# Moving part of a counting round from VectorE to ScalarE, and reordering ScalarE's queue around it

## The chip, the cores and the metric

One core of a Trainium2 chip runs one program. The metric is the device time of one execution in microseconds; the time before is the median of three runs, 6377.33 us (6376.1 to 6380.69). A profile of one execution of the kernel before stands beside it. Engines are named as in the profile: PE is TensorE (PEld its weight loads), DVE is VectorE, ACT is ScalarE, POOL is GpSimd, SP is SyncE.

## The reference

The kernel computes one block of a vision transformer over 64 images of 196 tokens and 192 features: a patch embedding with two layer norms, an attention in which each query keeps only its largest 78 of 196 scores, and a mixture of 8 experts of which 2 are used for each token. The part that matters here is the attention:

```
top_k = max(1, int(SPARSITY * tgt_len))                  # int(0.4 * 196) = 78
kth = jax.lax.top_k(attn_weights, top_k)[0][..., -1:]
sparse_weights = jnp.where(attn_weights >= kth, attn_weights, min_val)
attn = jax.nn.softmax(sparse_weights.astype(jnp.float32), axis=-1)
out = jnp.einsum('bhqk,bhkd->bqhd', attn, v)
```

There are 64 images, 12 heads and 196 queries, so 150,528 rows of 196 scores, and each needs its 78th largest score.

## The kernel before

**Tiling.** Two images form a pair; there are 32 pairs. The 24 heads of a pair form three head groups of 8 heads, called g = 0, 1, 2 here and in the code. The 8 x 196 score rows of a head group lie in 13 tiles of 121 rows (116 in the last), which are handled two at a time in 7 slots (`SLOTS`). The first three pairs and the last ones are written out, the others run in a hardware loop. When all pairs are done, the expert stage follows; the change does not touch it.

**What VectorE does for a head group.** It guesses a threshold for each row, counts how many scores lie at or above it, corrects the guess, and repeats. `first_guess` sets the first guess from the row's mean and its eighth largest score. Round one is counted by ScalarE alone: `signs_of(..., 1, 0)` (L1125) takes the sign of guess minus score over all 13 tiles and sums it, and VectorE turns the sums into counts (`counted`, L710). `next_guess` (L726 to L750) is a run of some 11 to 16 small operations on 121x13 elements; it ends with a predicated copy (L750). Round two is counted by VectorE itself, 13 tiles of `counts` (L719), followed by `next_guess`. Round three is shared: VectorE counts tiles 0 to 7, ScalarE tiles 8 to 12 (`SIGN_FROM` is 8). Then VectorE runs `smallest_kept` (L761, L768, L774: three operations for each tile) and `threshold`, waits until ScalarE's exponentials are there (`e_ok`), takes the `maxima` (L686) and the first guess of the next head group, and multiplies the exponentials of this one by the kept-or-not mask (`masks`, L830). In g = 1 VectorE also runs `gate_top` (L845) ahead of the maxima; it needs ScalarE's copy of the router's logits (L1208). In g = 2 it runs the statistics of the second layer norm for the next pair and `gate_mix`, which ends with `chosen` (L865).

**What the other engines do around it.** Each engine has its own program, in a fixed order written by hand, and engines meet at semaphores only. For a head group, at slot j = 0:

- POOL scales the masked exponentials E by the reciprocal row sums (`norm_p`, L551), and then forms the masked queries of the next head group (`q_masked`, L542), as soon as ScalarE has copied q and k (`prep`, L1082 and L1083). In g = 2 it runs the layer norm of the next pair instead (L529 to L537).
- PE transposes E in seven steps (`p_transposes`, L1345) into two PSUM buffers, so that step 2 waits until ScalarE has copied step 0 away. Behind them in PE's order stand P times V (`p_values`, L1358); in g = 0 the output projection (`project`, L1371 and L1372); in g = 2 the row numbers for the router (`rows`, L1390 to L1394), the transposes of the next pair's tokens (`transposes`, L1283) and its values and queries (L1315 to L1297); and then the scores of the next head group (`scores`, L1330).
- ACT takes its work in this order: the values and the queries and keys of the next head group (`values` L1091, `prep`; in g = 0 and 1), the seven copies of the transposed P out of PSUM (`pt_copy`, L1136), the five signs of round three (`signs_of(..., 2, SIGN_FROM)`), the 13 exponentials of this head group (`exps`, L1112), the copy of P times V (L1184), what the tokens of the next pair and the router need, and the seven copies of the next head group's scores S (`s_copy`, L1102), for which the maxima on VectorE wait. In g = 0 and 1 it then runs half of the next pair's patch embedding, and within it the 13 signs of round one.

Two semaphores tie the rounds: VectorE raises `guess_ok` when a guess is ready, ScalarE raises `cnt_ok` when its sums are. Before, each is raised twice for a head group.

Of the kernel before, what the change touches and what calls it, by code (L numbers as in the profile page):

```python
# [23 lines left out]
GROUPS = 3  # L24
ROWS = GH * TOK
TILES = 13
# [3 lines left out]
SIGN_FROM = 8  # L30
# [34 lines left out]
def rows_of(t):  # L65
    return min(TR, ROWS - t * TR)
# [23 lines left out]
def vit_kernel(nc, x, tok_W, tok_b, ln1_w, ln1_b, ln2_w, ln2_b, W_qkv, b_qkv, W_proj, b_proj,  # L90
# [12 lines left out]
    with ExitStack() as ctx:  # L103
# [6 lines left out]
        def sem(name):  # L110
            return ctx.enter_context(nc.semaphore(name))
# [172 lines left out]
        guess_ok, cnt_ok, rsB_ok = sem("guess_ok"), sem("cnt_ok"), sem("rsB_ok")  # L284
# [5 lines left out]
        def has(kk, g, j, d=0):  # L290

            return 0 <= PS * kk + SLOTS * g + j + d < PS * PAIRS
# [4 lines left out]
        def pair_ok(kk):  # L297
            return 0 <= kk < PAIRS
# [342 lines left out]
        def _(dve):  # L641
            chain = Count()

            def tick(ins):
                ins.then_inc(dve_c, 1)
                return chain.add()

            def need(v):
                if v:
                    dve.wait_ge(dve_c, v)  # L650
# [55 lines left out]

            def counted(k, g, nth, t0):

                dve.wait_ge(cnt_ok, 2 * (GROUPS * k + g) + nth)
                return tick(dve.tensor_scalar(cur[:, 1, t0:TILES], bal[:, t0:TILES], -0.5, TOK / 2, ALU.mult, ALU.add))  # L710

            def counts(g, v, tiles):

                need(v)
                for t in range(tiles):
                    R = rows_of(t)
                    if t > 1:
                        need(v - 1)
                    v = tick(dve.tensor_scalar(junk[0:R, t % 2, :], S[0:R, g, t, 0:TOK], cur[0:R, 0, t:t + 1], None, ALU.is_ge,  # L719
                                               ALU.add, accum_out=cur[0:R, 1, t:t + 1]))  # L720
                return v
# [161 lines left out]
            last, kept = [0], [0]  # L883
# [4 lines left out]
            def slot(k, kk, g, j):  # L888
                if g == 0 and j == 0 and kk > 0:
                    last[0] = 0  # L890
                if has(kk, g, j):
                    if j == 0:
                        last[0] = next_guess(counted(k, g, 1, 0), True)
                        if g == 2 and pair_ok(kk + 1):
                            dve.wait_ge(yb_ok, k + 2)
                            ln(h0, st2, mv2, ln2_stats)
                        last[0] = next_guess(counts(g, last[0], TILES), False)
                        need(last[0])
                        dve.sem_inc(guess_ok, 1)  # L899
                    elif j == 1:  # L900
                        counts(g, last[0], SIGN_FROM)
                        last[0] = next_guess(counted(k, g, 2, SIGN_FROM), False)
                    elif j == 3:
                        last[0] = smallest_kept(g, last[0])
                    elif j == 4:
                        last[0] = threshold(last[0])
                    elif j == 5:

                        dve.wait_ge(e_ok, GROUPS * k + g + 1)
                        kept[0] = last[0]  # L910
                        if has(kk, g, 0, SLOTS):
                            for i in range(SLOTS):
                                last[0] = maxima(*following(k, g), i)
                            last[0] = first_guess(following(k, g)[1], last[0])
                    elif j == 6:
                        repair(k, g, kept[0])
                        masks(g)
                if g == 0 and j == 3 and pair_ok(kk - 1):
                    dve.wait_ge(r1_ok, k)
                    ln(att, stA, mvA, lnA_stats)  # L920
                if g == 0 and j == 1 and pair_ok(kk + 1):
                    ln1(k + 1)
                if g == 1 and j == 4 and pair_ok(kk - 1):
                    gate_top(k - 1)
                if g == 2 and j == 0 and pair_ok(kk - 1):
                    gate_mix(k - 1)
                if g == 2 and j == 3 and pair_ok(kk - 1):
                    place(k - 1, kk - 1)

            schedule(dve, slot, chain, dve_c)  # L930

            def one(ins):
# [111 lines left out]
        def _(act):  # L1044
# [35 lines left out]
            def prep(k, g):  # L1080
                bank = ma_take()
                act.activation(qk[:, 0, 0:TOK], bank[:, 0:TOK], ACT.Copy)  # L1082
                act.activation(qk[:, 1, 0:TOK], bank[:, TOK:2 * TOK], ACT.Copy,  # L1083
                               accum_out=qk[:, 1, TOK:TOK + 1]).then_inc(qk_ok, 1)
# [31 lines left out]

            def signs_of(k, g, nth, t0):

                act.wait_ge(guess_ok, 2 * (GROUPS * k + g) + nth)
                v = []  # L1120
                for t in range(t0, TILES):
                    R = rows_of(t)
                    if len(v) > 1:
                        act.wait_ge(act_c, v[-2])
                    act.activation(signs[0:R, t % 2, :], S[0:R, g, t, 0:TOK], ACT.Sign, bias=cur[0:R, 0, t:t + 1],  # L1125
                                   scale=-1.0, accum_out=bal[0:R, t:t + 1]).then_inc(act_c, 1)
                    v.append(chain.add())
                act.wait_ge(act_c, v[-1])
                act.sem_inc(cnt_ok, 1)
# [35 lines left out]
            def slot(k, kk, g, j):  # L1165
                if g == 0 and j == 0:
                    taken[0] = 0
                if j == 0:
                    if g == 2 and pair_ok(kk - 1):
                        act.wait_ge(dm_ok, k)  # L1170
                        act.activation(e2[:], dm[:], ACT.Exp).then_inc(e2_ok, 1)
                    if g < 2 and has(kk, g, 0, SLOTS):
                        values((g + 1) % GROUPS)
                        prep(k, g)
                    if has(kk, g, 0, -SLOTS):
                        for i in range(SLOTS):
                            pt_copy(k, g, i)
                    if has(kk, g, 0):
                        signs_of(k, g, 2, SIGN_FROM)
                    if has(kk, g, 0):  # L1180
                        exps(k, g)
                if j == 1 and has(kk, g, 0, -SLOTS):
                    bank = ma_take()
                    act.activation(ot[:, (g - 1) % GROUPS, :], bank[:, 0:TOK], ACT.Copy).then_inc(ot_ok, 1)  # L1184
                    if g == 0:
                        if kk - 1 > 0:
                            act.wait_ge(lnA_stats, k - 1)
                            act.wait_ge(h1_ok, k - 1)
                        for i in range(2):
                            bank = ma_take()  # L1190
                            act.activation(att[:, 2 * i:2 * i + 2, :],
                                           bank[0:BT, 0:2 * EMB].rearrange("p (b e) -> p b e", e=EMB),
                                           ACT.Copy).then_inc(att_ok, 1)
                if j == 1 and g == 2 and pair_ok(kk - 1):
                    bank = ma_take()
                    act.activation(posf[:], bank[0:BT, 0:(NB + 1) * EX].rearrange("p (b e) -> p b e", e=EX),
                                   ACT.Copy).then_inc(rows_ok, 1)
                if j == 1 and g == 2 and pair_ok(kk + 1):
                    transposed(h0tA, h0tB, h0t_ok)
                    values(0)  # L1200
                    prep(k, g)
                if j == 1 and has(kk, g, 0, SLOTS):
                    for i in range(SLOTS):
                        s_copy(*following(k, g), i)
                if g == 1 and j == 1 and pair_ok(kk - 1):
                    transposed(h1tA, h1tB, h1t_ok)
                    bank = ma_take()
                    act.activation(lg[:], bank[0:BT, 0:NB * EX].rearrange("p (b e) -> p b e", e=EX),  # L1208
                                   ACT.Copy).then_inc(lg_ok, 1)
                if j == 2 and g == 1 and pair_ok(kk + 1):  # L1210
                    tok1(k + 1, (1,), lambda: group_end(k, kk, g))
                if g == 0 and j == 2 and pair_ok(kk + 1):
                    tok1(k + 1, (0,), lambda: group_end(k, kk, g))
                if j == 6 and has(kk, g, j) and (g == 2 or not pair_ok(kk + 1)):
                    group_end(k, kk, g)
# [328 lines left out]
```

## Time and profile before

| what | value |
|---|---|
| median of 3 runs | 6377.33 us (6376.1 to 6380.69) |
| profiled execution, span of the trace | 6368.9 us |
| DVE busy | 4608.8 us, 72% of the span |
| ACT busy | 2655.6 us, 42% |
| PE busy (PEld) | 3830.9 us, 60% (3182.2 us, 50%) |
| POOL busy | 2003.8 us, 31% |
| L719, VectorE's counts | 2016 tiles, 695.3 us, 412 ns each |
| L1125, ScalarE's signs | 1728 tiles, 766.0 us, 444 ns each |

The profile gives no time of its execution other than the span, which lies 8.4 us under the median of the runs. The page cuts the span into 40 slices. In slices 2 to 27 (the attention and what runs with it) DVE is shown at 8 or 9 tenths, while PE shows 5 to 6, ACT mostly 4 to 5 and POOL 2 to 4; in slices 30 to 37 (the experts) PE is at 7 to 9 and the others are low. The count of L719 divides by the 96 head groups into 21 tiles for each: 13 of round two and 8 of round three.

### The profile page before, as it was taken

What the parts mean: (1) busy time and instruction counts of PE and PEld (TensorE: products, weight loads), DVE (VectorE), ACT (ScalarE), POOL (GpSimd) and SP (SyncE); (2) the same over time, 40 slices, a digit from 0 to 9 for tenths busy, and PEclk for the clock granted to TensorE, in tenths of its full rate; (3) what the DMA queues carried; (4) which work ended last, traced back from release to release, by engine and by line L of the source; (5) the groups of instructions that cost most, each with busy time, mean ns of one, the idle gap of its engine ahead of it and who ended that gap; (6) DMA issues with size and microseconds to landing.
All of it is one profiled execution on the core that took longest, in us unless ns stands there. A gap on an engine that the chain in (4) does not pass through costs nothing.

```text
span 6368.9 us, 93494 instructions
## 1 busy us (share of the span) xinstructions
PE 3830.9 (60%) x20888; PEld 3182.2 (50%) x20888; DVE 4608.8 (72%) x22223; ACT 2655.6 (42%) x8351; POOL 2003.8 (31%) x2842
## 2 busy tenths in 40 slices
PE   3666556656565655565556656655557999999300
PEld 3445445545453544454435444444436888888300
DVE  4999999999998999999989999988882111111233
ACT  3555555555454454555545554544441222222111
POOL 3333333333433343333333333422330000000477
PEclk7667666766666666667666666666668999999655
DMA  2111111111111111111111111110001211111233
GB/s 26 11 21 18 15 14 14 16 14 14 20 15 14 14 18 14 14 16 14 14 14 14 18 18 14 17 14 10 6 10 57 64 58 53 53 53 54 70 95 91
DMA packets 733214, 174.19 MB, mean 27 GB/s; under 512 B 625564, under 2 KB 716022, under 8 KB 732896
## 3 DMA queue, kind: packets, MB, share of 16 engines
q1 hardware_dynamic: 707296, 131.24, 11.3%
q0 software_dynamic: 25600, 40.17, 2.4%
q14 instruction: 296, 2.42, 0.1%
q8 instruction: 22, 0.36, 0.0%
HBM read 110.34 MB, written 60.95 MB: 27 GB/s over the span
## 4 chain that ended last, share of the span: by engine, by line
DVE 59%; PE 21%; issue 8%; POOL 5%; DMA 2%; DVEq 2%; SPq 1%; ACT 1%; another core or an unknown queue 0%; POOLq 0%; ACTq 0%
DVE junk L719 10%; DVE E L830 8%; PE psM L1426 6%; DVE work L768 6%; DVE work L761 5%; DVE low L774 4%; DVE top L686 3%; POOL yg L615 3%; DVE cur L750 3%; PE psT L1416 2%; PE psT L1417 2%; PE psS L1330 2%; DVE st L664 2%; PE psX L1417 2%; PE psX L1416 2%
## 5 line engine op out<-in xcount | busy, mean ns | idle before, releaser
L1125 ACT ACTIVATE signs<-S,cur 121x196 bf16<-121x196 f32 (+1 forms) x1728 | 766.0, 444 | 1111.9 <-DVEq L899 810.5
L551 POOL TENSOR_SCALAR E<-E,rinv 121x196 f32<-121x196 f32 (+1 forms) x1248 | 572.1, 473 | 1345.3 <-DVE rinv L838 1343.6
L1330 PE MATMUL psS<-qk,qm 128*121 128x197 f32 (+1 forms) x2496 | 670.7, 436 | 485.7 <-ACT S L1102 357.3
L1330 PEld LDWEIGHTS psS<-qk,qm 128*121 128x121 f32 (+1 forms) x2496 | 585.2, 252 | 583.7 <-ACT S L1102 403.1
L1345 PE MATMUL psT<-ident,E 121*98 121x121 f32 (+1 forms) x2496 | 456.2, 334 | 452.8 <-POOL E L551 343.1
L719 DVE TENSOR_SCALAR_CACHE_REDUCE junk<-S,cur 121x196 bf16<-121x196 f32 (+1 forms) x2016 | 695.3, 412 | 13.3 <-DVE cur L750 10.9
L615 POOL DMA_INDIRECT yg<-moe_out,slot_c x256 | 253.7, 991 | 1224.4 <-DMA moe_out<-my 1139.8
L830 DVE SCALAR_TENSOR_TENSOR E<-S,kth,E 121x196 f32<-121x196 f32 (+1 forms) x1248 | 557.7, 485 | 92.8 <-DVE cur L701 47.3
L1345 PEld LDWEIGHTS psT<-ident,E 121*98 121x98 f32 (+1 forms) x2496 | 320.2, 157 | 583.6 <-POOL E L551 322.9
L768 DVE SCALAR_TENSOR_TENSOR work<-work,S 121x196 f32<-121x196 f32 (+1 forms) x1248 | 590.3, 473 | 0.0
L1426 PE MATMUL psM<-w,mh 128*128 128x192 f32 x2544 | 535.3, 333 | 1.6
L1102 ACT ACTIVATE S<-psS 121x394 f32<-121x394 f32 (+1 forms) x672 | 309.2, 474 | 439.6 <-PE psS L1330 437.4
L761 DVE TENSOR_SCALAR_CACHE_REDUCE work<-S,cur 121x196 f32<-121x196 f32 (+1 forms) x1248 | 490.7, 399 | 2.3
L1426 PEld LDWEIGHTS psM<-w,mh 128*128 128x128 f32 x2544 | 449.5, 192 | 65.3 <-issue 33.8
L1112 ACT ACTIVATE E<-S,nb 121x196 f32<-121x196 f32 (+1 forms) x1248 | 445.8, 444 | 22.7 <-ACT signs L1125 22.6
L1136 ACT ACTIVATE Pt<-psT 98x484 f32<-98x484 f32 (+1 forms) x672 | 347.1, 552 | 230.1 <-PE psT L1345 225.9
L542 POOL TENSOR_TENSOR qm<-qk,hmask 128x1568 f32<-128x1568 f32 x96 | 268.7, 2799 | 549.6 <-ACT qk L1083 534.4
L774 DVE MAX8 low<-work 121x8 f32<-121x196 f32 (+1 forms) x1248 | 434.0, 354 | 0.0
L1274 PE MATMUL psM<-w_tok,xT 128*98 128x192 f32 x1536 | 417.1, 454 | 16.6 <-ACT xT L1066 16.2
L979 DVE COPY mxA<-psT 128x256 f32<-128x256 f32 x106 | 45.0, 424 | 519.4 <-PE psT L1405 519.4
L988 DVE TENSOR_TENSOR my<-psM,b_bc 128x192 f32<-128x192 f32 x212 | 65.9, 352 | 463.3 <-PE psM L1426 463.3
L1274 PEld LDWEIGHTS psM<-w_tok,xT 128*98 128x98 f32 x1536 | 367.0, 245 | 54.1 <-ACT xT L1066 21.2
(247 smaller groups left out, 8801.1 us busy)
## 6 DMA issues: line engine op xcount, KB each, us to landing
xt<-in_x_dram SPq DMA_DIRECT2D x384, 98.0 KB
xin<-moe_in SPq DMA_DIRECT2D x106, 192.0 KB, 2.4
moe_out<-my SPq DMA_DIRECT2D x106, 192.0 KB, 2.0
moe_res<-h SPq DMA_DIRECT2D x32, 294.0 KB
res<-moe_res SPq DMA_DIRECT2D x32, 294.0 KB
out_dram<-res SPq DMA_DIRECT2D x128, 73.5 KB
w<-in_L_ffn_W_dram SPq DMA_DIRECT2D x16, 576.0 KB
w1A<-in_L_ffn_W_dram SPq DMA_DIRECT2D x16, 384.0 KB
```

Source lines behind the costliest of these rows:

```text
L551: ins = pool.tensor_scalar(E[0:R, t, :], E[0:R, t, :], rinv[0:R, t:t + 1], 1.0, ALU.mult, ALU.mult)
L719: v = tick(dve.tensor_scalar(junk[0:R, t % 2, :], S[0:R, g, t, 0:TOK], cur[0:R, 0, t:t + 1], None, ALU.is_ge, ALU.add, accum_out=cur[0:R, ...
L761: at[t] = tick(dve.tensor_scalar(work[0:R, t % 4, :], S[0:R, g, t, 0:TOK], cur[0:R, 0, t:t + 1], None, ALU.is_lt, ALU.add, accum_out=below ...
L768: at[u] = tick(dve.scalar_tensor_tensor(out=w, in0=w, scalar=-BIG, in1=S[0:R, g, u, 0:TOK], op0=ALU.mult, op1=ALU.subtract))
L774: at[u] = tick(dve.max(low8[0:R, u, :], work[0:R, u % 4, :]))
L830: v[j] = tick(dve.scalar_tensor_tensor(out=E[0:R, t, :], in0=S[0:R, g, t, 0:TOK], scalar=kth[0:R, t:t + 1], in1=E[0:R, t, :], op0=ALU.is_g ...
L1112: ins = act.activation(E[0:R, t, :], S[0:R, g, t, 0:TOK], ACT.Exp, bias=nb[0:R, t:t + 1], scale=SCALE)
L1125: act.activation(signs[0:R, t % 2, :], S[0:R, g, t, 0:TOK], ACT.Sign, bias=cur[0:R, 0, t:t + 1], scale=-1.0, accum_out=bal[0:R, t:t + 1]). ...
L1274: ins = pe.matmul(bank[0:BT, b * EMB:(b + 1) * EMB], xT[:, c, b * BT:(b + 1) * BT], w_tok[:, CH * (c % 2) + c // 2, :], start=(c == 0), st ...
L1330: ins = pe.matmul(psS[jj % 2][0:R, i, :], qm[:].rearrange("p h n -> p (h n)")[:, t * TR:t * TR + R], qk[:, 1, :], start=True, stop=True)
L1345: ins = pe.transpose(psP[j % 2][0:BT, i, f, 0:R], E[0:R, t, f * BT:(f + 1) * BT], ident[0:R, 0:R])
L1426: ins = pe.matmul(psY[b][:, 0:EMB], mh[:, c % 2, b * 128:(b + 1) * 128], w2[:, q, c, :], start=(c == 0), stop=(c == HC - 1))
```

## The change

Round two is now shared as round three was: VectorE counts tiles 0 to 7 and ScalarE takes the signs of tiles 8 to 12. So `guess_ok` and `cnt_ok` are raised three times for a head group. On ScalarE the five signs of round two stand first in slot 0; then come the exponential for the router (g = 2), the values, queries and keys (g = 0 and 1); then the five signs of round three, which now stand ahead of the seven copies of the transposed P; and then the exponentials. The order of the other engines is as before.

```diff
             def counted(k, g, nth, t0):
-                dve.wait_ge(cnt_ok, 2 * (GROUPS * k + g) + nth)
+                dve.wait_ge(cnt_ok, 3 * (GROUPS * k + g) + nth)
...
                     if j == 0:
                         last[0] = next_guess(counted(k, g, 1, 0), True)
+                        need(last[0])
+                        dve.sem_inc(guess_ok, 1)
                         if g == 2 and pair_ok(kk + 1):
                             dve.wait_ge(yb_ok, k + 2)
                             ln(h0, st2, mv2, ln2_stats)
-                        last[0] = next_guess(counts(g, last[0], TILES), False)
+                        counts(g, last[0], SIGN_FROM)
+                        last[0] = next_guess(counted(k, g, 2, SIGN_FROM), False)
                         need(last[0])
                         dve.sem_inc(guess_ok, 1)
                     elif j == 1:
                         counts(g, last[0], SIGN_FROM)
-                        last[0] = next_guess(counted(k, g, 2, SIGN_FROM), False)
+                        last[0] = next_guess(counted(k, g, 3, SIGN_FROM), False)
...
             def signs_of(k, g, nth, t0):
-                act.wait_ge(guess_ok, 2 * (GROUPS * k + g) + nth)
+                act.wait_ge(guess_ok, 3 * (GROUPS * k + g) + nth)
...
                 if j == 0:
+                    if has(kk, g, 0):
+                        signs_of(k, g, 2, SIGN_FROM)
                     if g == 2 and pair_ok(kk - 1):
                         act.wait_ge(dm_ok, k)
                         act.activation(e2[:], dm[:], ACT.Exp).then_inc(e2_ok, 1)
                     if g < 2 and has(kk, g, 0, SLOTS):
                         values((g + 1) % GROUPS)
                         prep(k, g)
+                    if has(kk, g, 0):
+                        signs_of(k, g, 3, SIGN_FROM)
                     if has(kk, g, 0, -SLOTS):
                         for i in range(SLOTS):
                             pt_copy(k, g, i)
-                    if has(kk, g, 0):
-                        signs_of(k, g, 2, SIGN_FROM)
                     if has(kk, g, 0):
                         exps(k, g)
```

## Rows read from the trace of the kernel before

**Rows 1.** The page, part 1: busy time, share of the span, instructions of each engine.
```profile
PE 3830.9 (60%) x20888; PEld 3182.2 (50%) x20888; DVE 4608.8 (72%) x22223; ACT 2655.6 (42%) x8351; POOL 2003.8 (31%) x2842
```

**Rows 2.** The page, part 4: the chain that ended last, by engine.
```profile
DVE 59%; PE 21%; issue 8%; POOL 5%; DMA 2%; DVEq 2%; SPq 1%; ACT 1%; another core or an unknown queue 0%; POOLq 0%; ACTq 0%
```

**Rows 3.** Waits of VectorE, 1000 to 4000 us: total, times, longest.
```profile
DVE top L686 <- ACT S L1102: 1.9, 12, 0.2
```

**Rows 4.** Timeline of VectorE, g = 1: start, duration (us), operation, idle before it.
```profile
2008.96 2.75 DVE L750 COPY_PREDICATED cur<-move,new 121x13 f32<-121x13 int32 x1
2011.76 0.42 DVE L719 TENSOR_SCALAR_CACHE_REDUCE junk<-S,cur 121x196 bf16<-121x196 f32 x1
...
2015.81 0.41 DVE L719 TENSOR_SCALAR_CACHE_REDUCE junk<-S,cur 116x196 bf16<-116x196 f32 x1
...
2018.22 0.18 DVE L750 COPY_PREDICATED cur<-move,new 121x13 f32<-121x13 int32 x1
...
2021.28 0.16 DVE L710 TENSOR_SCALAR cur<-bal 121x5 f32<-121x5 f32 x1
...
2036.75 0.37 DVE L845 MAX8 lg<-lg 98x8 f32<-98x8 f32 x4
```

**Rows 5.** Timeline of ScalarE, g = 1.
```profile
2018.49 0.46 ACT L1125 ACTIVATE signs<-S,cur 121x196 bf16<-121x196 f32 x1 [8.44 <-DVEq L899]
...
2021.06 4.65 ACT L1112 ACTIVATE E<-S,nb 121x196 f32<-121x196 f32 x13 [0.24 <-ACT signs L1125]
...
2034.96 0.20 ACT L1208 ACTIVATE lg<-psM 98x32 f32<-98x32 f32 x1 [1.66 <-PE psM L1381]
```

**Rows 6.** Timeline of GpSimd, g = 1 and g = 2.
```profile
2008.88 2.80 POOL L542 TENSOR_TENSOR qm<-qk,hmask 128x1568 f32<-128x1568 f32 x1
...
2060.73 1.80 POOL L537 TENSOR_TENSOR h<-h,ln2b_bc 98x768 f32<-98x768 f32 x1
```

**Rows 7.** Timeline of VectorE, the start of g = 0.
```profile
2101.68 3.18 DVE L710 TENSOR_SCALAR cur<-bal 121x13 f32<-121x13 f32 x1 [2.93 <-issue]
```

**Rows 8.** Timeline of ScalarE, g = 0.
```profile
2098.06 0.56 ACT L1091 ACTIVATE vz<-psM 98x64 f32<-98x64 f32 x4 [0.59 <-ACT signs L1125]
...
2099.01 1.11 ACT L1136 ACTIVATE Pt<-psT 98x484 f32<-98x484 f32 x2
...
2102.59 1.53 ACT L1136 ACTIVATE Pt<-psT 98x484 f32<-98x484 f32 x3 [0.39 <-PE psT L1345]
...
2143.74 0.46 ACT L1125 ACTIVATE signs<-S,cur 121x196 bf16<-121x196 f32 x1 [4.51 <-DVEq L704]
```

**Rows 9.** Timeline of VectorE, g = 2.
```profile
2063.98 0.18 DVE L750 COPY_PREDICATED cur<-move,new 121x13 f32<-121x13 int32 x1
...
2087.13 3.53 DVE L686 MAX8 top<-S 121x8 f32<-121x196 f32 x13 [0.16 <-ACT S L1102]
```

**Rows 10.** Timeline of ScalarE, the end of g = 2.
```profile
2088.84 0.93 ACT L1102 ACTIVATE S<-psS 121x394 f32<-121x394 f32 x2 [0.17 <-PE psS L1330]
```

**Rows 11.** Timeline of TensorE, one pair.
```profile
2026.35 5.70 PE L1330 MATMUL psS<-qk,qm 128*121 128x197 f32 x18 [12.95 <-ACT S L1102]
...
2053.60 2.84 PE L1358 MATMUL psM<-Pt,vz 98*32 98x196 f32 x32 [0.46 <-ACT Pt L1136]
2065.71 0.50 PE L1390 MATMUL psM<-posf,ident 98*98 98x8 f32 x2 [9.27 <-DVE chosen L865]
...
2072.06 1.55 PE L1283 MATMUL psM<-ident,h 98*128 98x98 f32 x8
...
2082.53 6.79 PE L1330 MATMUL psS<-qk,qm 128*121 128x197 f32 x26 [3.70 <-POOL qm L542]
...
2099.77 3.92 PE L1345 MATMUL psT<-ident,E 121*98 121x121 f32 x18 [0.26 <-ACT Pt L1136]
```

**Rows 12.** Busy time of each engine and granted clock (PEclk) in two stretches.
```profile
2065.70:2080.00 14.30, 12.54 (x62) 11.66 (x62) 14.03 (x76) 8.14 (x28) 0.41 (x1) 0.50 0.00 1
2104.40:2106.00 1.60, 1.50 (x32) 1.06 (x32) 1.46 (x10) 0.00 (x0) 0.43 (x1) 1.00 0.00 0
```

## The prediction

> **What bounds the kernel now.** I read the page first: VectorE is busy for 4608.8 us of 6368.9 [rows 1], and the chain that ended last is 59% VectorE and 21% TensorE [rows 2]. Work taken off VectorE therefore looks like time saved, if nothing else stands just behind it. So the second view is VectorE's waits in the steady stretch: among next to no waiting the reader finds twelve times, 1.9 us in all, in which the maxima of the next head group waited for ScalarE's copy of S [rows 3]. The waits are tiny, but they say that in one head group of three the copies arrive just when VectorE does. The third view, the timelines of one pair (2000 to 2150 us), shows where: in g = 2, where the maxima start after 0.16 us of waiting on S and end at 2090.66, 0.89 us after the last copy (2088.84 + 0.93 = 2089.77) [rows 9, 10]. There the chain through TensorE and ScalarE has no slack. In g = 1 the router's logits are copied by 2035.16, 1.59 us before `gate_top` takes them [rows 4, 5]. In g = 0 ScalarE is ready for the next round-one signs 4.51 us before VectorE's guess [rows 8].
>
> I call T the moment when VectorE raises the guess of round three (2018.40 in g = 1, where the predicated copy at 2018.22 ends [rows 4]), and T' the same moment after the change.
>
> **The five counts.** Thirteen counts start 4.05 us apart from first to last [rows 4], 0.338 us each, so five fewer give back 1.69 us. The added wait for ScalarE's sums costs VectorE one L710, 0.16 us [rows 4]; for raising the extra guess I put 0.2, a little more than such an operation. Gain: 1.69 - 0.36 = 1.33 us. ScalarE's five signs last from 2018.49 to 2020.82 (0.24 before the exponentials [rows 5]), 2.33 us, beside eight counts of 2.70, so the signs are ready first. Behind the waiting L710 stand only VectorE's own next guess and round three.
>
> **The masked queries.** On ScalarE the new signs go ahead of `values` and `prep`, so GpSimd's `q_masked` moves as well. Now it starts while VectorE is in the first `next_guess`: the predicated copy at 2008.96 takes 2.75 us where the later one takes 0.18, and ends with `q_masked` (2008.88 + 2.80) [rows 4, 6]; in g = 0 L710 takes 3.18 instead of 0.16 [rows 4, 7]. The counts L719 keep 0.41 throughout. After the change signs (2.33) and the copies of values, queries and keys (2098.06 to 2099.01, 0.95 [rows 8]) put `q_masked` some 3.5 us behind the first `next_guess`; the counts and L710 end at 2.9 behind it, and the second `next_guess` lasts 2.2 (from the end of the last count, 2016.22, to 2018.40 [rows 4]). So it falls into that run of small operations, and holds one of them for up to 2.8. What goes at one place (2.57 in g = 1, 3.0 in g = 0) comes back at the other; I take 2.6. The bounds are 0, if it meets nothing that it can hold, and 2.8.
>
> The Trainium skill (SBUF — State Buffer, "Who interferes with whom") says why it is one kind of operation and not another: GpSimd shares a port pair with VectorE's plain `tensor_scalar` and copies and with operations that have two SBUF inputs, and the later one blocks whole, while one with a single SBUF input that also writes an accumulator is left alone. The trace agrees with it on the predicated copy (2.75 us) and the counts (0.41) [rows 4, 6]. Without that rule the second `next_guess` would be free, and the sum below 2.6 us better in each of two head groups, 2 x 2.6 x 31 = 161 us, near 6400.
>
> So T' - T is -1.33 - 2.57 + 2.6 = -1.3 in g = 1, and -1.33 - 3.0 + 2.6 = -1.7 in g = 0. In g = 2 there is no `q_masked` here; the second `next_guess` already sits behind the layer norm's last operation, which ends at 2062.53 whatever VectorE counts, and finishes 1.63 us later (2064.16) [rows 6, 9]. Reached earlier, it has less left then: I take -1.0, between 0 and -1.33.
>
> **The copies of P.** This is the dear part. Seven `pt_copy` used to run beside rounds one and two, when ScalarE was idle (8.44 us ahead of the signs [rows 5]). Now they stand behind the signs of round three. TensorE has two buffers, so its third transpose step, and all that it has queued behind (P times V, rows, projection, tokens of the next pair, scores), waits for them. ScalarE's own exponentials and S copies wait too. The seven copies take 5.1 us (2099.01 to 2104.12 [rows 8]), paced by TensorE (18 transposes in 3.92 [rows 11]). Nothing hides them: from T' on ScalarE's queue is signs to T' + 2.4, copies from T' + 2.66 to T' + 7.8, exponentials, S. By head group:
>
> g = 0: ScalarE arrives 5.1 us later relative to VectorE where 4.51 were free: 0.6 lost. Net -1.7 + 0.6 = -1.1 us, with bounds -1.7 and 0.
>
> g = 1: from the start of the exponentials to the copied logits it took 14.1 us (2021.06 to 2035.16 [rows 5]). 5.1 - 1.59 = 3.5 us of stall for `gate_top`, if the rest runs as before. But TensorE now comes to the scores straight from transposes and P times V, not after 12.95 us of idling; the 18 matmuls that took 5.70 [rows 11] would take half of it at the higher clock level. So the stall is 0.7 to 3.5; I take 2.1, net +0.8.
>
> g = 2: before, the rows began 1.55 after T (2065.71 against 2064.16), set by `chosen`, on an idle TensorE [rows 11]. From there to the last S copy it took 24.06 us. After, the rows stand behind copies (T' + 7.8), 0.25 of waiting and P times V: 2.84 us as at 2053.60 [rows 11], so they start at T' + 10.9, the last S copy ends at T' + 35.0, the maxima 0.45 later. Before, the maxima ended at T + 26.5. That is +8.95 - 1.0 = +7.9 us. The other end: the clock. TensorE ran the whole way from the rows to the queries at 0.50, which is 1.2 GHz, though it was busy 12.54 of 14.30 us; P times V at 2104.4 ran at 1.00, 2.4 GHz, right behind a run of transposes, and took 1.6 instead of 2.84 [rows 11, 12]. If transposes raise the clock here too, P times V gives back 1.3, the rows (6.35 us to 2072.06) up to 3.2, and tokens, values, queries and scores up to 5 more; then the chain is no later than VectorE and the gain of 1.0 stays. Bounds -1.0 and +7.9; the rows of the same chain lie at the lower level, so I stay near that end and give back 1.6 (the upper level for P times V and rows in about half of the pairs at best, and never long): +6.3.
>
> **The sum.** -1.1 + 0.8 + 6.3 = +6.0 us for a pair, times 31 pairs with a successor: +186 us. On the profiled span of 6368.9 that makes 6555; the runs' median lies 8.4 us above the span, so 6563 for the median.
>
> **Rivals.**
> A, faster: TensorE's clock rises during the transposes in nearly all pairs and holds until the scores. For it: 1.00 at 2104.4. Against: 0.50 through 14.30 us of rows and projections [rows 12]. Then g = 2 gains 1.0, g = 1 0.6 (-1.3 + 0.7), g = 0 1.7: -3.3 x 31 = -102 us, 6275. It decides where the chain from the rows to the last S copy, 24.06 us before, takes under some 16: the rows start at T' + 9.6 with a fast P times V, and VectorE without a stall needs S by T' + 26; at some 18 the pair comes out even.
> The Trainium skill (TensorE: Matmul & The Clock Gate, "What you observe") has activity release the clock once matmul work is sustained. By that rule the transposes and P times V would bring the rows to the upper level, which is this rival's 6275. The trace agrees for P times V at 2104.4 (1.00) and not for the stretch from 2065.7, where 12.54 us of busy TensorE stayed at 0.50 [rows 12].
> B, near nothing: the clock is up in most pairs, g = 2 loses some 3 us and g = 0 and 1 give it back: within 13 us of 6377. Same evidence.
> C, slower still: the lower level everywhere, the stalls at their upper ends, 0 + 2.2 + 7.9 = +10.1 x 31 = +313, 6690. For it: every chain of before starts at 0.50. Against: scores that follow scores speed up.
> D, the shared round misses: ScalarE's signs of round two come late by 0.5 us in each of 96 head groups, +48 on top, 6611. Against: 0.37 us of slack in the signs, and ScalarE idle when the guess comes. It decides when signs and their start exceed 2.70 us.
>
> **Chances.** The forecast (+50 to +300) 0.76, A 0.12, B 0.05, C 0.05, D 0.02. About 13 us, 0.2%, is what can be told from no change. Faster 0.12, same 0.05, slower 0.83. The forecast's own bounds are per pair -1.7 - 0.6 + 4.0 and 0 + 2.2 + 7.4, some +53 to +298; the range reaches a little to both sides, 6410 to 6685, which leaves out A, B and the tail of C.
>
> **What would show it.** L719 at 1536 tiles, L1125 at 2208. VectorE's waits: the maxima L686 on ScalarE's S some 5 to 8 us in each g = 2, the logits L845 some 2 us in each g = 1, where before there was 0.16. No 2.75 us copy in the first `next_guess`, but one long operation in the second. ScalarE's L1136 directly behind L1125, TensorE's rows starting at T' + 9 to 11 with PEclk at 0.50. If VectorE shows no such waits, the copies were hidden and the step on `pt_copy` is wrong; if L710 waits for the signs, the step on the counts is.

## The result and the profile after

The changed kernel takes 6541.46 us (6535.9 to 6568.73, 4 runs) where the kernel before takes 6376.72 us (6375.66 to 6380.69): ratio 1.0269, 95% interval 1.0249 to 1.0288. It is slower by some 165 us. The forecast was 6563 with a range of 6410 to 6685.

The profiled execution is the longest of the four, span 6567.0 us, 198 more than before. Part 1 of its page and the first line of its chain of waits answer to [rows 1, 2]; then the two groups of counts and signs.

```profile
PE 3790.7 (58%) x20888; PEld 3170.6 (48%) x20888; DVE 4406.9 (67%) x21359; ACT 2877.2 (44%) x9311; POOL 2010.7 (31%) x2842
...
PE 32%; DVE 26%; issue 18%; ACT 9%; POOL 9%; DMA 2%; DVEq 2%; SPq 1%; another core or an unknown queue 0%; ACTq 0%; POOLq 0%
...
L1128 ACT ACTIVATE signs<-S,cur 121x196 bf16<-121x196 f32 (+1 forms) x2208 | 978.9, 444 | 1142.7 <-DVEq L895 513.3
...
L719 DVE TENSOR_SCALAR_CACHE_REDUCE junk<-S,cur 121x196 bf16<-121x196 f32 x1536 | 532.9, 412 | 22.1 <-DVE cur L750 22.1
```

The change does what it says: 480 tiles have gone from L719 to L1128. VectorE is busy 201.9 us less than before, and idle 400 us more (6567.0 - 4406.9 = 2160.1 against 1760.1), which is the 198. Its share of the chain of waits has fallen from 59% to 26%, and TensorE's has risen from 21% to 32%: the bound has moved. Where VectorE idles stands in its waits from 1000 to 4000 us (total, times, longest), which cover 20 pairs:

```profile
DVE top L686 <- ACT S L1105: 150.8, 101, 9.0
...
DVE lg L845 <- ACT lg L1213: 48.5, 20, 2.8
...
DVE stA L672 <- POOL att L585: 21.8, 14, 1.6
```

The first line was 1.9 us in 12 waits before [rows 3], the others were not there. That is 7.5 us a pair for the copies of S, 2.4 for the logits, 1.1 for the attention's sum in g = 0.

Now the timelines. VectorE, GpSimd and ScalarE in g = 1, against [rows 4 to 6]:

```profile
1922.35 2.83 DVE L733 TENSOR_SCALAR move<-sa 121x13 int32<-121x13 f32 x1
...
1926.20 0.18 DVE L750 COPY_PREDICATED cur<-move,new 121x13 f32<-121x13 int32 x1
...
1947.51 0.37 DVE L845 MAX8 lg<-lg 98x8 f32<-98x8 f32 x4 [2.72 <-ACT lg L1213]
```
```profile
1922.35 2.80 POOL L542 TENSOR_TENSOR qm<-qk,hmask 128x1568 f32<-128x1568 f32 x1 [4.06 <-ACT qk L1086]
```
```profile
1928.98 1.04 ACT L1139 ACTIVATE Pt<-psT 98x484 f32<-98x484 f32 x2 [0.19 <-ACT signs L1128]
...
1933.33 0.83 ACT L1139 ACTIVATE Pt<-psT 98x484 f32<-98x484 f32 x2 [0.23 <-PE psT L1350]
1934.04 4.64 ACT L1115 ACTIVATE E<-S,nb 121x196 f32<-121x196 f32 x13
...
1947.17 0.20 ACT L1213 ACTIVATE lg<-psM 98x32 f32<-98x32 f32 x1 [1.64 <-PE psM L1386]
```

The reader is to see two things. `q_masked` now starts in the second `next_guess` and a comparison on 13 columns (L733) takes 2.83 us, to the end of `q_masked`. And the copies of P stand directly behind the signs; they push the exponentials some 5 us back and the logits arrive 2.72 us after VectorE asks for them.

VectorE and TensorE in g = 2, against [rows 9, 11]:

```profile
1974.26 0.18 DVE L750 COPY_PREDICATED cur<-move,new 121x13 f32<-121x13 int32 x1
...
2001.60 0.63 DVE L686 MAX8 top<-S 121x8 f32<-121x196 f32 x2 [6.47 <-ACT S L1105]
...
2006.43 1.74 DVE L686 MAX8 top<-S 121x8 f32<-121x196 f32 x5 [0.27 <-ACT S L1105]
```
```profile
1977.69 3.92 PE L1350 MATMUL psT<-ident,E 121*98 121x121 f32 x18 [18.09 <-ACT Pt L1139]
1982.20 1.54 PE L1363 MATMUL psM<-Pt,vz 98*32 98x196 f32 x32 [0.59 <-ACT Pt L1139]
1983.67 0.34 PE L1395 MATMUL psM<-posf,ident 98*98 98x8 f32 x2
...
1989.16 1.55 PE L1288 MATMUL psM<-ident,h 98*128 98x98 f32 x8
...
1999.17 7.76 PE L1335 MATMUL psS<-qk,qm 128*121 128x197 f32 x26 [3.70 <-POOL qm L542]
```

TensorE stands 18.09 us before its third transpose step, waiting for the first copy of P. The row numbers start 9.23 us after the guess of round three (1974.44), where they started 1.55 after it; and the maxima end at 2008.17, 33.73 after it, where they ended 26.5 after it. No wait of L710 for ScalarE's signs of round two is in the list from 1000 to 4000 us, so rival D is out.

### The profile page after: what moved, and what is told of

Read it like the earlier page. It is cut to its first block, busy times and chain, and to the rows that moved or that the text cites. A ratio compares the mean times of both kernels' runs of the same rounds, so it can differ in the third digit from the quotient of the medians.

```text
span 6567.0 us, 93950 instructions
## 1 busy us (share of the span) xinstructions
PE 3790.7 (58%) x20888; PEld 3170.6 (48%) x20888; DVE 4406.9 (67%) x21359; ACT 2877.2 (44%) x9311; POOL 2010.7 (31%) x2842
## 4 chain that ended last, share of the span: by engine, by line
PE 32%; DVE 26%; issue 18%; ACT 9%; POOL 9%; DMA 2%; DVEq 2%; SPq 1%; another core or an unknown queue 0%; ACTq 0%; POOLq 0%
PE psS L1335 9%; DVE E L830 8%; PE psM L1431 6%; ACT E L1115 4%; PE psT L1350 3%; DVE move L733 3%; POOL yg L615 3%; DVE junk L719 3%; ACT signs L1128 2%; PE psT L1421 2%; PE psT L1422 2%; PE psX L1422 2%; PE psX L1421 2%; DVE top L686 2%; PE psM L1376 2%
## 5 line engine op out<-in xcount | busy, mean ns | idle before, releaser
L1128 ACT ACTIVATE signs<-S,cur 121x196 bf16<-121x196 f32 (+1 forms) x2208 | 978.9, 444 | 1142.7 <-DVEq L895 513.3
L1350 PE MATMUL psT<-ident,E 121*98 121x121 f32 (+1 forms) x2496 | 507.6, 369 | 1649.3 <-ACT Pt L1139 1426.4
L1350 PEld LDWEIGHTS psT<-ident,E 121*98 121x98 f32 (+1 forms) x2496 | 375.2, 176 | 1774.5 <-issue 1654.9
L719 DVE TENSOR_SCALAR_CACHE_REDUCE junk<-S,cur 121x196 bf16<-121x196 f32 x1536 | 532.9, 412 | 22.1 <-DVE cur L750 22.1
L686 DVE MAX8 top<-S 121x8 f32<-121x196 f32 (+1 forms) x1248 | 358.1, 351 | 257.7 <-ACT S L1105 247.6
L768 DVE SCALAR_TENSOR_TENSOR work<-work,S 121x196 f32<-121x196 f32 (+1 forms) x1248 | 456.4, 366 | 0.0
L1279 PE MATMUL psM<-w_tok,xT 128*98 128x192 f32 x1536 | 405.2, 444 | 32.3 <-ACT xT L1069 32.3
L1128 ACT ACTIVATION_READ_ACCUMULATOR signs<-S,cur 121x1 f32 (+1 forms) x2208 | 411.8, 187 | 0.0
```

Of the source, the lines that this page charges most:

```text
L686: v = tick(dve.max(top8[0:rows_of(t), t, :], S[0:rows_of(t), g, t, 0:TOK]))
L768: at[u] = tick(dve.scalar_tensor_tensor(out=w, in0=w, scalar=-BIG, in1=S[0:R, g, u, 0:TOK], op0=ALU.mult, op1=ALU.subtract))
L1350: ins = pe.transpose(psP[j % 2][0:BT, i, f, 0:R], E[0:R, t, f * BT:(f + 1) * BT], ident[0:R, 0:R])
```

## The experiments

The order of ScalarE's queue in slot 0 is what most of these kernels change. The edits below are to that list, in the changed kernel unless the text says otherwise; `PT` stands for the loop over `pt_copy`, `VP` for `values` and `prep`, `E2` for the router's exponential, `S2` and `S3` for the signs of rounds two and three.

**The copies first.**
```diff
-S2; E2; VP; S3; PT; exps
+E2; VP; PT; S2; S3; exps
```


> The changed kernel with ScalarE's slot 0 in the order of before: router's exponential, values and prep, the seven copies of P, and then both shared rounds' signs (two, three), then the exponentials. Theory (the copies of P behind the signs of round three hold up TensorE's queue): the copies end at about the first next_guess (2104.1 against 2106.3 in g=0, 2010.1 against 2011.7 in g=1, 2053.5 against 2053.0 in g=2, there covered by the layer norm's statistics), so the chain behind them is not late, q_masked is back in the first next_guess, and the five counts give 1.33, 1.33 and about 1.0 us: 3.7 x 31 = 115 us under the kernel before, about 6262. Rival 1 (splitting the round is itself the loss, since ScalarE has no room for 480 more signs): as slow as the changed kernel, about 6540. Rival 2 (the loss is q_masked moved into the second next_guess): about 6377 or a little under.

Measured: 6300.32 us, ratio to before 0.9883 (0.9866 to 0.9899). With all 480 tiles on ScalarE the kernel is faster than before, so the split is not the loss; the order of ScalarE's queue is, 241 us of it. This edit also puts `q_masked` back into the first `next_guess`; the next experiment moves the copies alone. VectorE's waits from 1000 to 4000 us in this kernel:

```profile
DVE top L686 <- ACT S L1105: 2.9, 12, 0.4
...
DVE cur L710 <- ACTq L1132: 2.5, 8, 0.6
```

The 150.8 us for S are down to 2.9 and the wait for the logits is gone. But the gain is 76 us, not the 115 expected: 2.5 us a pair instead of 3.7. As means over the 31 pairs of the two traces, VectorE comes from round one to the guess of round three 1.20, 1.37 and 0.77 us sooner in g = 0, 1 and 2, nearly as expected. In g = 2, 0.4 of it comes back where the maxima meet the copies of S, since that chain had no slack before either. Another 0.4 us a pair comes back between the maxima and the next round one, where the masks start 0.3 us later in g = 0 and 1; why they do was not tried.

**The copies between the two rounds of signs.**
```diff
-S2; E2; VP; S3; PT; exps
+S2; E2; VP; PT; S3; exps
```


> The changed kernel with one edit: the seven copies of P stand between values/prep and the signs of round three. q_masked still falls into the second next_guess. Theory: copies end some 8.5 us after the first next_guess where the guess of round three comes at 7.8 in g=0 and g=1 (10.4 in g=2), so the signs of round three are some 0.4 us late there and nothing else: g=0 -1.3, g=1 -0.9, g=2 -1.0, -3.2 x 31 = -99, about 6278. Rival 1 (the split itself): about 6540. Rival 2 (q_masked in the second next_guess): about 6540, as it stays there.

Measured: 6331.8 us, 0.9933 (0.9916 to 0.9949). Both rivals fall: the signs are split and `q_masked` sits in the second `next_guess` as in the changed kernel, and yet 210 us are gone. This is the cleanest measure of what the late copies cost. It is 54 us above what was expected. The wait of L710 for the signs of round three, foreseen at 0.4, is there (from 1000 to 4000 us, 0.34 each):

```profile
DVE cur L710 <- ACTq L1132: 11.9, 35, 0.4
```

39 us of the 54 are those by which the kernel with the copies first missed too.

**The order alone**, in the kernel before, with all 13 tiles of round two still on VectorE:
```diff
-E2; VP; PT; S2; exps
+E2; VP; S2; PT; exps
```


> The kernel before with one edit: the seven copies of P stand behind the signs of round three. VectorE still counts all 13 tiles of round two, q_masked stays in the first next_guess. Theory: the whole delay without the gain of the counts: the changed kernel's time plus 1.33 + 1.33 + 1.0 us for a pair, 6541 + 115 = about 6655. Rival 1 (the split itself): about 6377, no change. Rival 2: about 6377 too.

Measured: 6611.91 us, 1.0367 (1.035 to 1.0385), 235 us slower than before. One move in ScalarE's queue does the damage by itself. The split then seems worth 6611.9 - 6541.5 = 70 us behind late copies and 76 us behind early ones, but that these agree is in part chance. From one round one to the next (means over the 31 pairs of the traces), the split gains 0.7, 1.1 and 0.7 us in g = 0, 1 and 2 behind early copies; between this run and the changed kernel g = 0 and 1 lose 0.2 and 1.5 and g = 2 gains 3.4. Two other things differ there. `q_masked` did not stay in the first `next_guess` in g = 1 as expected: it starts 1.6 us after the end of it on average, beside the counts, where in the kernel before it started 2.8 us ahead of that end. And in g = 2 P times V runs at the upper clock level in 3 of 30 pairs, in the changed kernel in 24.

**Values, queries and keys first.**
```diff
-S2; E2; VP; S3; PT; exps
+VP; S2; E2; S3; PT; exps
```


> The changed kernel with one edit: values and prep go ahead of the signs of round two, so that q_masked starts when norm_p ends, as before; the copies of P stay behind the signs of round three. Theory (the stall of 2.6 us only changes place): within 15 us of the changed kernel, 6530 to 6560. Rival 2 (moving q_masked is the loss): 2 x 2.6 x 31 = 161 us less, about 6380.

Measured: 6573.56 us, 1.0307 (1.029 to 1.0324), 32 us above the changed kernel and so outside the 15 us. The 161 us of the rival don't show, but the run is not clean. Only in g = 0 is `q_masked` back in the first `next_guess`; in g = 1 it starts 1.1 us after the end of it on average, beside the counts, and g = 1 gains 1.8 us a pair. The signs of round two, now behind `values` and `prep`, come late there, a wait that the changed kernel does not have (1000 to 4000 us):

```profile
DVE cur L710 <- ACTq L1132: 14.3, 18, 0.8
```

In the traces the loss stands in g = 2, where the waits for S went from 150.8 to 215.6 us. P times V runs at the upper clock level in 5 of 30 pairs here, in 24 of the changed kernel, and the maxima end 35.4 us after the guess on average instead of 33.2. Why the clock is lower there stays open. That the moved `q_masked` is not the loss is shown by the copies between the two rounds.

**The copies early in g = 2 only, and in g = 0 and 1 only.**
```diff
-S2; E2; VP; S3; PT; exps
+if g == 2: PT            # the other kernel: if g < 2
+S2; E2; VP; S3
+if g < 2: PT             # the other kernel: if g == 2
+exps
```


> The changed kernel with the copies of P put back ahead of the signs in g = 2 only; g = 0 and 1 stay as changed. Theory (per head group: g=2 loses by far the most, as the end of its chain sets VectorE's maxima; in the changed kernel's trace the maxima of g=2 end 30.9 to 36.3 us after the guess of round three, in the kernel with the copies first 26.8 to 27.4): 6.8 x 31 = 210 us less than the changed kernel, about 6330. Rival (the loss is spread evenly, as all three head groups pay the same 5.1 us of copies): a third of the 241 us between the changed kernel and the one with the copies first, about 6460.

Measured: 6378.26 us, 1.0004 (0.9994 to 1.0013). It recovers 163 of the 241 us, two thirds, not a third: g = 2 is the dear one, though less than the 210 expected. The wait for S falls from 150.8 to 5.2 us, the one for the logits stays (53.1 us in 21 waits).

> The changed kernel with the copies of P put back ahead of the signs in g = 0 and 1 only. Theory: g=1 loses 2.8 us (maxima end at 26.0 instead of 23.3 after the guess), g=0 next to nothing, so 2 to 3 us a pair, 60 to 95 us less than the changed kernel, about 6460. Rival (spread evenly): two thirds of 241 us less, about 6380.

Measured: 6588.15 us, 1.0327 (1.0311 to 1.0342), 47 us slower than the changed kernel, against both expectations. Its waits from 1000 to 4000 us:

```profile
DVE top L686 <- ACT S L1105: 183.1, 89, 9.2
...
DVE cur L710 <- ACTq L1132: 45.3, 39, 1.8
```

The edit did two things at once. It took away the wait for the logits (no line is left of it), and it made the signs of round two late: the first `next_guess` is no longer held by `q_masked`, so it ends before the seventh copy is made, and L710 waits 1.16 us a time. So this run says nothing clean of the share of g = 1. The waits for S in g = 2 also grew by 32 us in 20 pairs, without an edit there; P times V was at the upper clock level in 17 of 30 pairs, in the changed kernel in 24.

**TensorE kept busy.** In the changed kernel, g = 2 only:
```diff
                         for i in range(SLOTS):
+                            if i == 2 and g == 2 and pair_ok(kk):
+                                pe.wait_ge(guess_ok, 3 * (GROUPS * k + g) + 2)
+                                for _ in range(32):
+                                    pe.matmul(psX[:, 0:EMB], ident[:], wqkvA[:, 0:EMB], start=True, stop=True)
                             p_transposes(k, g, i)
```


> The changed kernel with one addition that computes nothing that is used: in g = 2, once the guess of round two is there, TensorE runs 32 matmuls of 192 columns into an unused PSUM bank between its second and third transpose step, about 13 us, until the copies of P begin. They cost TensorE no time that it needs, if they end by then. Theory (the end of the chain in g=2 lies between 30.9 and 36.3 us after the guess of round three because TensorE runs the transposes, P times V and the rows now at the lower, now at the upper clock level): the row numbers take 3.5 us instead of 5.6 to 6.5 in most pairs, the maxima end at about 30.5, some 2.5 x 31 = 80 us less than the changed kernel, about 6460. Rival (the clock is not what sets the spread, or the matmuls only stand in the way): 6540 or more.

Measured: 6498.73 us, 1.0194 (1.0177 to 1.0211): 43 us less than the changed kernel, by matmuls that nobody reads. The wait for S fell from 150.8 to

```profile
DVE top L686 <- ACT S L1105: 96.3, 83, 5.5
```

So TensorE's clock is a term of the stall. Half of the expected 80 us came. P times V now runs at the upper level in all 30 pairs instead of 24 and the row numbers start 8.25 us after the guess instead of 9.48 on average, but they themselves take 4.5 us instead of 4.9, not 3.5, as the clock falls again among them. The maxima end 30.8 to 31.7 us after the guess, where they ended 30.7 to 36.3. This is no way to write the kernel; early copies cost nothing and give 241 us.

**A kernel that beats both.** First five copies ahead of the signs of round two and two behind them; then, with that, the copy of the queries put ahead of the signs of round three:
```diff
-E2; VP; PT; S2; S3; exps                                    # the copies first
+E2; VP; PT[0:5]; S2; PT[5:7]; S3; exps
+E2; values; keys; PT[0:5]; S2; PT[5:7]; queries; S3; exps   # g = 0 and 1
```


> The kernel with the copies first (6300) with one edit: five of the seven copies of P ahead of the signs of round two, two between rounds two and three. Theory: the signs of round two no longer wait for the last copies (L710 waited 2.5 us in all from 1000 to 4000 us, 8 times), TensorE's last two transposes come some 3 us later where they have 5 us: the same within 8 us, 6292 to 6308. Rival (any copy behind a sign delays TensorE's chain): 1.1 us in g=2 and 1, some 6360.

Measured: 6292.02 us, 0.9865 (0.985 to 0.988): as expected.

> The kernel before this one in the list, with one more edit: in g = 0 and 1 ScalarE copies the keys early as before, but the queries only when the guess of round three is there, just ahead of that round's signs. So q_masked (2.8 us) runs beside VectorE's eight counts (2.7 us) instead of beside a next_guess. Theory (q_masked holds the small operations and not the counts): the first next_guess loses its stall of 2.6 to 3.0 us in both, the signs start 0.35 us later: 2.2 x 2 x 31 = 139 us less than the kernel without this edit, about 6160. Rival (the stalls are not GpSimd's doing, or come back wherever q_masked is put): about 6300.

Measured: 6211.33 us, 0.9739 (0.9726 to 0.9752), 81 us less, not 139. The timelines of VectorE and GpSimd in g = 1 of this kernel:

```profile
1942.61 0.18 DVE L750 COPY_PREDICATED cur<-move,new 121x13 f32<-121x13 int32 x1
...
1947.84 0.18 DVE L750 COPY_PREDICATED cur<-move,new 121x13 f32<-121x13 int32 x1
...
1949.54 0.41 DVE L719 TENSOR_SCALAR_CACHE_REDUCE junk<-S,cur 121x196 bf16<-121x196 f32 x1
...
1950.89 0.46 DVE L710 TENSOR_SCALAR cur<-bal 121x5 f32<-121x5 f32 x1
```
```profile
1948.53 2.80 POOL L542 TENSOR_TENSOR qm<-qk,hmask 128x1568 f32<-128x1568 f32 x1 [5.97 <-ACT qk L1096]
```

`q_masked` runs from 1948.53 to 1951.33, beside the counts, which keep their 0.41 us, and holds only L710, by 0.3 us. That part is as the theory has it. The missing 58 us stand in one new wait of 1000 to 4000 us:

```profile
DVE cur L710 <- ACTq L1141: 43.0, 41, 1.8
```

A faster first `next_guess` asks for the signs before ScalarE has made five copies. So fewer copies ahead:

```diff
-PT[0:5]; S2; PT[5:7]
+PT[0:4]; S2; PT[4:7]        # the other kernel: PT[0:3]; S2; PT[3:7]
```


> The kernel with the late queries, with four copies of P ahead of the signs of round two and three behind them. Theory (its first next_guess now ends 2.6 us earlier, ahead of the fifth copy, so the signs of round two come late and L710 waits for ScalarE: 43.0 us in 41 waits from 1000 to 4000 us, about 64 us in all): half or more of that goes, 6170 to 6185. Rival (the rest of the stalls sits elsewhere): 6211.

Measured: 6158.88 us, 0.9659 (0.9643 to 0.9675), 11 us below the range expected; the wait of L710 is down to 7.7 us.

> The same with three copies ahead and four behind. Theory: L710 of round two waits no more; the last copies end about as the guess of round three comes, 5.4 us behind the first next_guess against 5.2, so round three's signs are up to 0.3 us late: 6150 to 6180. Rival: 6211.

Measured: 6144.95 us, 0.9641 (0.9625 to 0.9657), 5 us below the range expected and the fastest: 232 us under the kernel before. L710 no longer waits for ScalarE at all from 1000 to 4000 us. The late signs were the missing 58 us and a little more.

## Why the forecast held, and where its steps missed

**Slower, by the copies of P: right.** The order alone costs 235 us and undoing it alone gives 210.

**The size: two overestimates that partly cancel.** The forecast put +10.0 us a pair on the late copies (0.6 + 2.1 + 7.3) and -4.0 on the counts and masked queries (1.7 + 1.3 + 1.0). By the kernel with the copies first the late copies cost 241 us, 7.8 a pair, and the rest gives 76, 2.5 a pair; that kernel has `q_masked` in its old place, for which the forecast had put almost the same. So +6.0 came near the +5.3 of the medians (165 us over 31 pairs) in part by luck. By head group, the two profiled executions give, as means over 31 pairs in us, changed kernel minus kernel before:

| | L710 of round one to the guess of round three | from there to the end of the maxima | from there to the next L710 of round one | sum | forecast |
|---|---|---|---|---|---|
| g = 0 | -1.69 | -0.47 | +1.05 | -1.1 | -1.1 |
| g = 1 | -1.35 | +2.41 | +0.29 | +1.4 | +0.8 |
| g = 2 | -0.80 | +6.56 | -0.13 | +5.6 | +6.3 |

That is +5.9 us a pair, 182 of the 198 us; the rest lies outside these pairs. In the third column the forecast had only the 0.6 us of g = 0.

**The five counts and the masked queries: right.** The first column was put at -1.7, -1.3 and -1.0. The stall of `q_masked` did move from the first `next_guess` to the second, whole, 2.83 us. By the rule of the Trainium skill (SBUF — State Buffer, "Who interferes with whom") a comparison without an accumulator can be held by GpSimd and a count is not. L733 at 2.83 us beside `q_masked`, and the counts at 0.41 beside it in the kernel with the late queries, agree with it. The counts of [rows 4], on which the forecast leaned, showed nothing of this: the first starts at 2011.76, when `q_masked` has ended (2008.88 + 2.80 = 2011.68).

**g = 1: mechanism right, stall a little short.** 2.1 us of waiting for the logits were taken, the mean is 2.4 (48.5 / 20) and the pair above has 2.72. The 18 matmuls of the scores took 4.94 us there instead of 5.70, so less of the lower clock level was won back than the middle between the bounds.

**g = 0: the sum right, by terms that were not in it.** The forecast had 0.6 us from ScalarE's lateness at the round-one signs, and none showed there. What showed is a wait of VectorE for GpSimd's sum of attention and input (L672 on L585, 1.1 us a pair): the projection stands behind the late P times V too, and its result goes through GpSimd. Another 1.05 us went between the maxima and the next round one, part of it waiting for ScalarE's `missed_i`, which the masks need. Against these stands a gain that follows from the same lateness. Before, GpSimd's sum and the one behind it (L591) ran beside `smallest_kept` and held its middle operation (L768), which takes 0.35 us by itself:

```profile
1961.16 1.81 POOL L585 TENSOR_TENSOR att<-att,hb 98x768 f32<-98x768 f32 x1 [3.88 <-ACT att L1191]
```
```profile
1961.57 1.62 DVE L768 SCALAR_TENSOR_TENSOR work<-work,S 121x196 f32<-121x196 f32 x1
...
1963.71 1.46 DVE L768 SCALAR_TENSOR_TENSOR work<-work,S 121x196 f32<-121x196 f32 x1
```

Now they run when VectorE waits, and L768 in g = 0 is down from 5.9 to 4.0 us.

**g = 2: the stall right, the clock given too little.** With +6.3 us the maxima were to end 33.85 us after the guess; they end at 33.2 on average, and at 33.73 in the pair above. The row numbers start at 9.23 there, not 10.9, because P times V ran at the upper level (1.54 us), as in 24 of 30 pairs (all but the first and the last). The forecast had 35.45 us for the lower level and gave back 1.6 of it for the clock, with the upper level in half of the pairs at best; the mean lies 2.3 below it. The clock differs from pair to pair at the same place of the program. While the row numbers ran it stayed at 1.00 in 11 of the 30 pairs, fell from 1.00 to 0.50 in 13 and was at 0.50 throughout in 6, and the maxima ended 30.7 to 31.0, 32.3 to 34.2 and 35.2 to 36.3 us after the guess. The rows below are busy time and granted clock (PEclk) while the row numbers run, in one pair of each kind, and then how VectorE's first wait for S came out in the first and the last of them (the middle one, 6.47, stands above):

```profile
1687.00:1690.40 3.40, 3.40 (x41) 3.40 (x42) 3.40 (x17) 3.13 (x11) 0.00 (x0) 1.00 0.00 0
...
1983.60:1989.30 5.70, 5.70 (x43) 5.63 (x40) 5.70 (x27) 3.29 (x10) 0.00 (x0) 0.59 0.00 0
...
2159.80:2166.40 6.60, 6.60 (x43) 6.55 (x40) 6.60 (x32) 1.99 (x8) 0.00 (x0) 0.50 0.00 0
```
```profile
1702.54 0.63 DVE L686 MAX8 top<-S 121x8 f32<-121x196 f32 x2 [1.29 <-ACT S L1105]
...
2178.86 0.63 DVE L686 MAX8 top<-S 121x8 f32<-121x196 f32 x2 [8.91 <-ACT S L1105]
```

The same row numbers, with the first matmuls behind them, take 3.4 us at 1.00 (2.4 GHz), 5.7 at 0.59 and 6.6 at 0.50 (1.2 GHz), and the wait for S goes from 1.29 to 8.91 us with them and what follows. The faster rival A had the clock at the upper level up to the scores. In no pair did it last: in the 11 pairs it fell behind the row numbers (mean 0.53 to 0.54 from there to the scores), the chain to the last copy of S took 20.7 to 20.9 us where A asked for under 16, and no pair of g = 2 gained. The lower level of rival C held from P times V to the end of the row numbers in 6 pairs. The Trainium skill (TensorE: Matmul & The Clock Gate, "What you observe"), by which sustained matmul work releases the clock, agrees with the 1.00 in P times V and with the busy TensorE of the experiment. In the pair at 0.59 the clock fell although TensorE is shown busy for all of 5.70 us; there the rule, as the forecast had used it, did not hold, and the measurement decides.

**The sum of VectorE's time left one gain out.** L768 fell from 590.3 to 456.4 us of busy time. Some 59 us of this are the 1.9 us a pair of g = 0, which shortened VectorE's path. The other 74 are g = 2, where `q_masked` used to run beside `smallest_kept` and now comes when VectorE waits for S; as that wait stands right behind, most of this can't have shortened anything. How much did was not tried.

What stays open: why the profiled execution of the changed kernel is 25 us above the median of its four, when those of the kernel before lie within 5. The mean granted clocks of the four fit a cause in the clock: 0.709 in the one of 6568.73 us, 0.713 in 6543.5, 0.714 in 6539.42 and 0.718 in 6535.9. Four executions show no more than that, and what sets the clock from pair to pair is open too.

## What to carry to other kernels

An engine that is idle early and busy late is not free to take its copies later: ask whose buffers those copies free, and what that engine has queued behind the step which waits for the buffer. Look for the place where a wait is tiny but regular (here 0.16 us of waiting for S): there two chains may end together, and a delay on the second one is then paid nearly in full (here the row numbers came 8.0 us later after the guess and the maxima 6.6) while a gain on the first is partly lost. When an operation that holds another engine's port is moved, look where it falls, and move it beside work that it can't hold: that, with the early copies, turned a change worth +165 us into one worth -232.

## What the runs showed of the hardware

A VectorE operation on 13 columns, 0.17 to 0.21 us by itself, took 2.83 us when it started in the same hundredth of a microsecond as GpSimd's product (both at 1922.35), while counts kept 0.41 us beside the same product. An operation with two tiles as inputs (L768) took 1.62 us instead of 0.35 beside a sum on GpSimd. Among the row numbers the granted clock fell from 1.00 to 0.50 in 13 of 30 pairs and stayed at 1.00 in 11, at the same place of one program; in a pair where it was 0.50 from their start, it stayed there for 6.6 us though TensorE is shown busy for all of them. And 12 us of matmuls whose result nobody reads, put where TensorE only waited, made the whole kernel 43 us faster.
